# The last two slabs' products in row block order, each row block with an epilogue and a store of its own

## What was changed

On the narrow path, TensorE takes the last two slabs of the last group together and in row block order: all eight chunks for `acc[0]`, then all for `acc[1]`, and so on, with a signal behind each row block. In place of one epilogue in which each step runs over all four row blocks, each row block has its own, and VectorE interleaves the first half of block r with the second half of block r - 1 and the last step of block r - 2. ScalarE scales a block's sums and takes the exponentials of the block before; ELU's minimum moves from VectorE to a ReLU of the negated value on ScalarE. GpSimd makes the inverse deviation of a block at a time. SyncE stores each block (64 KB), where ScalarE stored two at a time (128 KB). The old epilogue of the last group is now in the general branch alone, and the new one is inside the narrow branch, SyncE's last wait too.

```diff
...
@@ -271,7 +275,13 @@
                 with sp.Fori(1, NC) as i:
                     sp.wait_ge(scores_ready, i)
                     sp.dma_start(adj_row, adj_rows[:, bass.ds(i, 1), :]).then_inc(row_landed, 16)
-            sp.wait_ge(out_stored, 16 * (NG + 1))
+            with sp.If(path_of(sp) == 1):
+                for r in range(RB):
+                    sp.wait_ge(y_ready, NG + r)
+                    sp.dma_start(out_rows[:, (NG - 1) * RB + r, :], y_out[:, r, :]).then_inc(out_stored, 16)
+                sp.wait_ge(out_stored, 16 * (NG - 1 + RB))
+            with sp.Else():
+                sp.wait_ge(out_stored, 16 * (NG + 1))
 
         @block.gpsimd
         def _(pool):
@@ -348,11 +358,19 @@
             epilogue(0)
             with pool.Fori(1, NG - 1) as g:
                 epilogue(g)
-            pool.wait_ge(mv_ready, NG)
-
-            tt(veps[:, :], mv[:, :, 1], number(1, few), ALU.add).then_inc(pool_step, 1)
-            pool.wait_ge(pool_step, 2 + (NG - 1) * STEPS + 1)
-            tt(rstd[:, :], veps[:, :], number(2, few), ALU.pow).then_inc(rstd_ready, 1)
+            done = 2 + (NG - 1) * STEPS
+            with pool.If(path_of(pool) == 1):
+                for r in range(RB):
+                    one = slice(r, r + 1)
+                    pool.wait_ge(tail_mv, r + 1)
+                    tt(veps[:, one], mv[:, r, 1:2], numbers[:, 1:2], ALU.add).then_inc(pool_step, 1)
+                    pool.wait_ge(pool_step, done + r + 1)
+                    tt(rstd[:, one], veps[:, one], numbers[:, 2:3], ALU.pow).then_inc(rstd_ready, 1)
+            with pool.Else():
+                pool.wait_ge(mv_ready, NG)
+                tt(veps[:, :], mv[:, :, 1], number(1, few), ALU.add).then_inc(pool_step, 1)
+                pool.wait_ge(pool_step, done + 1)
+                tt(rstd[:, :], veps[:, :], number(2, few), ALU.pow).then_inc(rstd_ready, 1)
 
         @block.scalar
         def _(act):
@@ -497,6 +515,19 @@
                 elu(g)
                 store(g)
 
+            def lower_sums(r):
+                act.wait_ge(sums_done, (RB - 1) * (NG - 1) + r + 1)
+                i = (NG - 1) * RB + r
+                for part, k, factor in ((neg_part, 2, beta), (rest_part, 1, alpha)):
+                    nc.scalar.activation(part[:, r, :], acc[r][:, k * C1:(k + 1) * C1], ACT.Copy,
+                                         scale=factor[:, i:i + 1]).then_inc(part_ready, 1)
+
+            def lower_exp(r):
+                act.wait_ge(tail_h, r + 1)
+                nc.scalar.activation(hneg[:, r, :], h[:, r, :], ACT.Relu, scale=-1.0).then_inc(tail_exp, 1)
+                act.wait_ge(tail_exp, 2 * r + 1)
+                nc.scalar.activation(hneg[:, r, :], hneg[:, r, :], ACT.Exp, scale=-1.0).then_inc(tail_exp, 1)
+
             def last_group(g):
 
                 for r in range(RB):
@@ -510,7 +541,13 @@
                 group(0, True)
                 for g in range(1, NG):
                     group(g, False)
-                evacuate(NG - 1)
+                load_res(NG - 1)
+                act.wait_ge(total_ready, NG - 1)
+                for r in range(RB):
+                    lower_sums(r)
+                    if r:
+                        lower_exp(r - 1)
+                lower_exp(RB - 1)
             with act.Else():
                 act.wait_ge(high_pool, VQ)
                 general_group(0)
@@ -518,8 +555,8 @@
                     general_group(g)
                 for r in range(RB):
                     general_rows((NG - 1) * RB + r)
-            load_res(NG - 1)
-            last_group(NG - 1)
+                load_res(NG - 1)
+                last_group(NG - 1)
 
         @block.vector
         def _(dve):
@@ -748,6 +785,68 @@
                 nc.vector.tensor_copy(spare[:, :], neg_max[:, :])
                 aggregate()
 
+            tail = [0]
+
+            def mark(ins):
+
+                ins.then_inc(tail_step, 1)
+                tail[0] += 1
+                return tail[0]
+
+            def finish(r, b, e):
+
+                ahead, behind = r < RB, 0 <= b < RB
+                if ahead:
+                    i = (NG - 1) * RB + r
+                    weight, one = mix[:, r, D:C1], slice(r, r + 1)
+                    dve.wait_ge(part_ready, 2 * (RB * (NG - 1) + r) + 2)
+                    upper = mark(nc.vector.scalar_tensor_tensor(mix[:, r, :], acc[r][:, 0:C1], alpha[:, i:i + 1],
+                                                                neg_part[:, r, :], ALU.mult, ALU.add))
+                if behind:
+                    dve.wait_ge(tail_exp, 2 * b + 2)
+                    raised = mark(nc.vector.scalar_tensor_tensor(hpos[:, b, :], hneg[:, b, :], -1.0, h[:, b, :],
+                                                                 ALU.add, ALU.max))
+                if ahead:
+                    dve.wait_ge(tail_step, upper)
+                    mixed = mark(nc.vector.tensor_tensor(mix[:, r, :], mix[:, r, :], rest_part[:, r, :], ALU.add))
+                if behind:
+                    dve.wait_ge(tail_step, raised)
+                    if b == 0:
+                        dve.wait_ge(x_res_landed, 16 * NG)
+                    joined = mark(nc.vector.tensor_tensor(hpos[:, b, :], hpos[:, b, :], x_res[:, b, :], ALU.add))
+                if ahead:
+                    dve.wait_ge(tail_step, mixed)
+                    if r == 0:
+                        dve.wait_ge(res_ready, NG - 1)
+                    nc.vector.tensor_scalar(empty[:, one], weight, 0.0, None, ALU.is_equal).then_inc(inverse_ready, 1)
+                    full = mark(nc.vector.scalar_tensor_tensor(den[:, one], weight, 0.0, weight, ALU.is_equal, ALU.add))
+                if behind:
+                    dve.wait_ge(tail_step, joined)
+                    if b == 0:
+                        dve.wait_ge(y_ready, NG - 1)
+                    counted = mark(nc.vector.bn_stats(bn[:, b, :], hpos[:, b, :]))
+                if ahead:
+                    dve.wait_ge(tail_step, full)
+                    turned_over = mark(nc.vector.reciprocal(rden[:, one], den[:, one]))
+                    dve.wait_ge(inverse_ready, 2 * (NG - 1) + r + 1)
+                    filled = mark(nc.vector.scalar_tensor_tensor(fill[:, r, :], mean_wh[:, :], empty[:, one],
+                                                                 mix[:, r, 0:D], ALU.mult, ALU.add))
+                if behind:
+                    dve.wait_ge(tail_step, counted)
+                    nc.vector.bn_aggr(mv[:, b, :], bn[:, b, :]).then_inc(tail_mv, 1)
+                if ahead:
+                    dve.wait_ge(tail_step, turned_over)
+                    scaled = mark(nc.vector.tensor_scalar(rscale[:, one], rden[:, one], wh_max[:, 0:1], None, ALU.mult))
+                if ahead:
+                    dve.wait_ge(tail_step, max(scaled, filled))
+                    nc.vector.tensor_scalar(h[:, r, :], fill[:, r, :], rscale[:, one], None, ALU.mult).then_inc(tail_h, 1)
+                if e >= 0:
+                    dve.wait_ge(rstd_ready, e + 1)
+                    if e == 0:
+                        dve.wait_ge(out_stored, 16 * (NG - 1))
+                    nc.vector.tensor_scalar(y_out[:, e, :], hpos[:, e, :], mv[:, e, 0:1], rstd[:, e:e + 1],
+                                            ALU.subtract, ALU.mult).then_inc(y_ready, 1)
+
             def last_group(g):
 
                 invert(g)
@@ -796,8 +895,8 @@
                 with dve.Fori(1, NG - 1) as g:
                     group(g, False)
                 group(NG - 1, False, True)
-                combine(NG - 1)
-                total(NG - 1)
+                for r in range(RB + 2):
+                    finish(r, r - 1, r - 2)
             with dve.Else():
 
                 dve.wait_ge(high_pool, VQ)
@@ -894,6 +993,27 @@
                 if chunks[-1] == SC - 1:
                     ins.then_inc(psT_ready, 1)
 
+            def one_block(m, pos, neg, c, r, start, stop):
+
+                at = (c * RB + r) * P
+                values_of = V[:, m * SC + c, :, :]
+                mm(acc[r][:, 0:2 * C1], pos[:, at:at + P], values_of[:, 0:2, :],
+                   start=start, stop=False, skip_group_check=True)
+                for k in (2, 3):
+                    ins = mm(acc[r][:, 2 * C1:3 * C1], neg[:, at:at + P], values_of[:, k, :],
+                             start=False, stop=stop and k == 3, skip_group_check=True)
+                return ins
+
+            def last_products(g):
+
+                pe.wait_ge(neg_ready, NG * SLABS)
+                for r in range(RB):
+                    for m in range(SLABS - AHEAD, SLABS):
+                        pos, neg = (pick(g, m % PB).bitcast(F8) for pick in (pos_words, neg_words))
+                        for c in range(SC):
+                            ins = one_block(m, pos, neg, c, r, False, m == SLABS - 1 and c == SC - 1)
+                    ins.then_inc(sums_done, 1)
+
             def products(g, m, taken, turns=None):
 
```

(17 more changed lines are left out.)

## The program it belongs to

```python
def _L0_gnn_ref(h, adj, W, a):
    ALPHA = 0.2
    MASK_VAL = -9000000000000000.0
    Fout = W.shape[1]
    Wh = h @ W
    a1, a2 = (a[:Fout, 0], a[Fout:, 0])
    e = (Wh @ a1)[:, None] + (Wh @ a2)[None, :]
    e = jnp.where(e > 0, e, ALPHA * e)
    e = jnp.where(adj > 0, e, MASK_VAL)
    attention = jax.nn.softmax(e, axis=1)
    h_prime = attention @ Wh
    return jax.nn.elu(h_prime)
x = _layernorm(x + _L0_gnn_ref(x, adj, L0_gnn_W, L0_gnn_a), axis=-1)
```

## Where the time went without the edit

| | |
|---|---|
| time, median of 3 runs | 1087.76 us |
| the profiled execution | 1089.0 us, span 1087.1 us |
| busy over the span | PE 96%, DVE 76%, ACT 81%, POOL 17% |
| 1060.00 to 1067.50 us | PE busy 7.50 us, DVE 1.42, ACT 0.00, granted clock 1.00 |
| 1070.00 to 1087.10 us | PE busy 1.25 us, DVE 9.17, ACT 3.06, POOL 1.21 |
| transposes of the last slab | start at 1059.86 us; products only after them |
| products of a chunk and a row block | 0.23 us apart (rows at 1070.73 and 1070.96) |

### Profiler output for the unedited kernel

The page is one execution under the profiler, slowest core; times in us unless marked ns, Lnnn a source line. Parts: engine busy times, 40 slices in busy tenths (PEclk is TensorE's granted clock), DMA queues, the critical chain, the costliest instruction groups (busy, mean ns, idle before and its releaser), DMA issues.

```text
span 1087.1 us, 35693 instructions
## 1 busy us (share of the span) xinstructions
PE 1049.0 (96%) x13699; PEld 989.9 (91%) x13699; DVE 823.4 (76%) x2273; ACT 884.0 (81%) x1078; POOL 180.7 (17%) x195
## 2 busy tenths in 40 slices
PE   8978899999999999999999999999999999999994
PEld 8868899999999999999999999999999999999993
DVE  4699987777778777777777777777777777777873
ACT  6899797878979787888969787896978788797941
POOL 0330021120112121120212112021212111021210
PEclk9989999999999999999999999999999999999997
DMA  5776787887978787896977788797878789697710
GB/s 148 264 270 233 231 289 242 302 277 262 323 260 283 272 275 264 287 326 217 318 274 272 258 296 298 243 325 266 274 270 283 262 283 326 235 304 272 264 45 22
DMA packets 165170, 283.08 MB, mean 260 GB/s; under 512 B 9264, under 2 KB 33968, under 8 KB 165040
## 3 DMA queue, kind: packets, MB, share of 16 engines
q1 hardware_dynamic: 147712, 272.66, 73.8%
q10 hardware_dynamic: 17328, 8.46, 2.6%
HBM read 276.89 MB, written 4.19 MB: 259 GB/s over the span
## 4 chain that ended last, share of the span: by engine, by line
PE 89%; DVE 7%; issue 2%; ACT 1%; DMA 0%; POOL 0%; DVEq 0%; POOLq 0%; ACTq 0%
PE acc L917 42%; PE acc L914 39%; PE psT L892 5%; DVE values L591 4%; PE acc L840 1%; DVE scratch L640 1%; DVE scratch L648 1%; PE psT L828 1%; DVE packed L621 1%; PE psT L851 1%; DVE x_sign L627 0%; DMA a_in<-in_L_gnn_a_dram 0%; ACT mask L404 0%; ACT scratch L451 0%; ACT rest_part L451 0%
## 5 line engine op out<-in xcount | busy, mean ns | idle before, releaser
L917 PE MATMUL acc<-values,shared 128*128 128x129 f16 x7680 | 894.8, 221 | 0.0
L914 PE MATMUL acc<-values,shared 128*128 128x258 f16 x3840 | 891.9, 272 | 0.0
L917 PEld LDWEIGHTS acc<-values,shared 128*128 128x128 fp8e4 x7680 | 748.8, 98 | 50.3
L404 ACT ACTIVATE mask<-slabs 128x2048 uint8<-128x2048 int32 x256 | 488.8, 1910 | 0.2
L432 ACT ACTIVATE x_sign<-s_row,steep_t 128x512 uint8<-128x512 f32 x512 | 341.5, 721 | 109.3 <-POOL scratch L345 101.3
L914 PEld LDWEIGHTS acc<-values,shared 128*128 128x128 fp8e4 x3840 | 377.0, 98 | 0.0
L640 DVE SCALAR_TENSOR_TENSOR shared<-psT,x_sign 128x256 int32<-128x256 int32 x480 | 181.5, 420 | 210.7 <-PE psT L892 205.1
L627 DVE TENSOR_SCALAR x_sign<-s_row,neg_t 128x512 uint8 (+1 forms) x512 | 271.0, 572 | 0.0
L648 DVE SCALAR_TENSOR_TENSOR shared<-psT,shared 128x256 int32<-128x256 int32 x480 | 179.7, 416 | 0.0
L892 PE MATMUL psT<-ident_h,packed 128*128 128x128 f16 x1024 | 106.0, 219 | 16.5 <-DVE scratch L648 15.4
L621 DVE SCALAR_TENSOR_TENSOR packed<-mask 128x256 int32<-128x256 int32 x256 | 108.9, 426 | 0.0
(11 more groups left out here) (91 smaller groups left out, 447.1 us busy)
## 6 DMA issues: line engine op xcount, KB each, us to landing
slabs<-in_adj_dram SPq DMA_DIRECT2D x512, 512.0 KB, 4.8
x_sign<-in_x_dram SPq DMA_DIRECT2D x16, 256.0 KB, 2.7
scratch<-in_x_dram ACTq DMA_DIRECT2D x16, 256.0 KB, 3.0
out_dram<-scratch ACTq DMA_DIRECT2D x15, 256.0 KB, 2.3
out_dram<-scratch ACTq DMA_DIRECT2D x2, 128.0 KB, 1.9
w_in<-in_L_gnn_W_dram ACTq DMA_DIRECT2D x1, 64.0 KB, 2.1
a_in<-in_L_gnn_a_dram ACTq DMA_DIRECT2D x1, 1.0 KB, 3.7
```

The costliest lines, as they stand in the source:

```text
L404: nc.scalar.activation(mask[m % MB], slab[m % RING], ACT.Sign).then_inc(mask_ready, 1)
L914: mm(acc[r][:, 0:2 * C1], pos[:, at:at + P], values_of[:, 0:2, :], start=start, stop=False, skip_group_check=True)
L917: ins = mm(acc[r][:, 2 * C1:3 * C1], neg[:, at:at + P], values_of[:, k, :], start=False, stop=stop and k == 3, skip_group_check=True)
```

## On the chip

The kernel needs nearly the same time, 0.44% less.

The changed kernel took 1082.96 us (median of 5 runs, 1081.6 to 1083.19) against 1087.62 us (5 runs) for the kernel before: a ratio of 0.9956, 95% interval 0.9944 to 0.9968, which is 4.8 us. The profiled execution took 1083.08 us with a span of 1081.3 us.

The account below looks back on a forecast made before the run. TensorE was taken to bound the kernel to its last product at 1071.24 us, with a 15.9 us VectorE-led chain behind it. Chain gain 4.0, exit beside the store 0.4: 1087.8 - 4.0 + 0.4 = 1084.2 us, range 1082.9 to 1086.0.

Parts of the forecast that it names:

- TensorE's work and its end: Products of the last two slabs: reordering adds no TensorE work, so TensorE still ends at 1071.2 us.
- fall behind TensorE and set the pace: VectorE's block epilogues: about 3.0 us per block, while TensorE's row blocks end about every 1.83 us.
- The pace: VectorE's time per block in the new epilogue: about 3.0 us, h of block 0 near 1068.4, block 3 near 1077.3.
- The eleven steps: VectorE's dependent or interleaved steps between two values of h: about 2.2 us, at 0.22 to 0.28 per 128x128 step.
- the five short steps: Short VectorE steps within a block's epilogue: 0.1 to 0.2 us each.
- The way through ScalarE: VectorE's wait for a block's two dependent ScalarE steps: some 0.75 us, at 0.34 us per step.
- From the end of the last h to the end of the last y_out: Behind block 3's h: ScalarE 0.75, join, statistics and aggregate 1.1, GpSimd 1.4, y_out 0.3 us, ending at 1080.8.
- GpSimd's: GpSimd's part between the last block's aggregate and its y_out: 1.4 us.
- The exit: VectorE's 2.84 us of issue at its branch's end leaves mid-chain and returns behind the last y_out, perhaps 0.4 us.
- the longer of two: Behind the last y_out, exit and store of about 2.3 us run together; the longer costs perhaps 0.4 us more than before.
- SyncE's exit: SyncE's last wait now lies inside its branch, whose other arm is short; nothing was counted for it.
- The bad case: Dependent steps cost 3.5 us per block instead of 3.0, and SyncE's branch exit adds 2.8 after its wait: 1088.5 us.

## Review

### Why the prediction was right in its direction and too careful in size

Forecast were 1084.2 us, range 1082.9 to 1086.0; measured 1082.96, by the ratio 4.8 us faster where 3.6 were forecast. The median sits at the very edge of the range: the way was right, the size was not.

The gain has two causes. The main one is the exit of VectorE's branch: with VectorE's old epilogue moved inside the branches and nothing else changed, the kernel was 3.0 us faster (1084.41 us against 1087.71 beside it, by the ratio), and the 2.92 us of idle time between two steps fell to 0.03. The smaller one, 2.0 us, is the new order of the products together with the epilogues by row block. The tails, from the end of the last product to the end of the span, were 15.86 us before, 13.07 with the exit moved alone, 15.04 with block epilogues and the old order of products, and 11.03 in the changed kernel. So the block epilogues by themselves, with all that came with them on ScalarE, GpSimd and SyncE, cost 2.0 us, as each further block takes VectorE 2.57 us, and the order gives 4.0, as the first h comes 4.1 us earlier beside products that run anyway. The new order under the one old epilogue was not run.

Point by point:

- TensorE's work and its end were to stay. Right: in the changed kernel block 0 was summed 5.4 us ahead of the last product, and no wait of TensorE came in; the 0.97 us by which its last product was earlier in the profile lies ahead of the change.
- VectorE was to fall behind TensorE and set the pace. Right: 2.57 us for a block against 1.8. With the old order, where all four blocks were ready almost together, the stretch from block 0's h to the last y_out was the same 11.17 us.
- The pace was put at 3.0 us for a block. This is the step that failed, the mis-sized term: it was 2.57. The eleven steps from the join of one block (the step that puts the two halves of its ELU together) to the end of h of the next were counted with 2.2 us and took 1.86 (1070.63 to 1072.49). After a step of 128 columns the next starts 0.20 to 0.25 us later, near what was counted; after four of the five short steps (one to six columns) it is only 0.06 to 0.09 us (0.22 after the last, ahead of h), where 0.1 to 0.2 was counted. The way through ScalarE took 0.71 us (1072.49 to 1073.20), where 0.75 was counted: right. The three rounds from block 0's h to block 3's took 7.72 us in place of 8.9.
- From the end of the last h to the end of the last y_out 3.5 us were counted, and it took 3.2 (1075.05 to 1078.22). The term that was too long is GpSimd's: 1.4 us was what VectorE idles for four columns, whose power took 1.01 us, and for one column, whose power took 0.55 us, it was 0.9 (1076.94 to 1077.88).
- The exit was to leave the chain and come back behind the last y_out beside the store, for 0.4 us. That something comes back there was right, but it was 0.77 us, and the mechanism was another than the longer of two: the exit's instruction fetch slowed the store itself, a term that the forecast did not have. With VectorE's general arm cut from the changed kernel, the last store landed after 1.5 us in place of 2.6, and the stretch behind the last y_out fell from 3.08 to 1.97 us. By luck this miss takes 0.4 us off the other: up to the last y_out the tail was 1.6 us shorter than forecast (7.95 against 9.6, the forecast's 1080.8 less 1071.2).
- SyncE's exit was counted as nothing. Right: in the changed kernel it waited 2.3 us for the last store from about 1078.6, and the span ended 0.4 us after that.
- The bad case, a block at 3.5 us and an exit of 2.8 us behind SyncE's wait, did not come: a block took 2.57, and SyncE paid nothing.

### What to carry to other kernels

Look for a gap of "issue" right behind a run-time branch in a tail: when the arm that isn't taken is long, leaving the taken one cost 2.9 us here against 0.2 with a short one, and a tail's code belongs inside the branch, so that the exit runs beside the last stores. An epilogue cut into blocks pays if the blocks are also ready apart: against the exit's move alone, it lost 2.0 us here with the producer's old order and won 2.0 with the new one. To cost interleaved small steps, count the distance of their starts, not their durations: here 0.06 to 0.09 us for most of the short steps, which last 0.15 to 0.18. A hand-over between VectorE and ScalarE showed as only 0.03 us between the end of one step and the start of the next.

### What the runs showed of the hardware

- VectorE's exit from a taken branch over a long arm takes 2.9 us as idle time on its own chain (0.24 us with a short arm).
- The same fetch, running beside a 64 KB store, takes it from 1.5 to 2.6 us to landing, 1.1 us at the end of the program. The first of the four stores met an instruction packet too and took 2.6 us, with the long arm and the short one; a middle one, without a packet, took 1.5. With VectorE's old epilogue inside its branches and two stores of 128 KB, the packet came 0.5 us ahead of their bytes, and they landed in 2.0 us against 1.9 in the kernel before. With the products in the old order all bytes of the first store were in 0.3 us ahead of the packet, and it took 1.6 us. So what seems to count is whether a share of the store is still to come when the packet does; the distance of the two was not varied by itself.
- A step over 128 columns, alternating with another chain's, starts 0.20 us after the one ahead in most places; where a step waits for the one right ahead of it, as in the last block (1075.77, 1076.10, 1076.43), it is 0.33 us.
- Executions of one kernel spread by 1.1 to 2.6 us (the kernel before 1086.33 to 1088.88 in 20 runs). In the profiles before and after the change 1.0 us of difference lay ahead of the change, and the granted clock from 60 to 80 us was 0.86 in one and 0.95 in the other. The clock there doesn't explain it alone: with the old order of products it was 0.88, and the last product ended at 1070.26, as at 0.95 (1070.27). What does stays open.
